# A feature-interaction kernel: Gram products of two samples each, two to a pack, on halves of TensorE's columns

## The diff under test

A Gram product takes 2 samples (52 x 52). The two pairs of a pack write the partitions 0 to 51 and 64 to 115 of the same bank, which are two halves of TensorE's columns. `featT` is laid out in pairs. The last tile reads the same `featT`, with one product per sample (26 x 26) on four quarters of the columns, so `feat_last`, its clearing and the two copies into it go away. `gram` has a region for each of the two tiles of a group, and a copy into it waits for the stores of the group before, no longer for those of the tile before. The splits of late table pieces and the one-hots of group 1 change places in group 0, and two warming products go. In the tail the transfers `last_gram` to `x1` are dealt out anew over the three queues, the splits of the tile before come behind the last Gram copies, and the scaling of `h2` goes from ScalarE to VectorE.

```diff
-GRAM_M = PACK * PAIR_G
-ROWS = 32
-LAST_M = (PACK - 1) * ROWS + PAIR_G
+HALVES = 2
+PER_HALF = PACK // HALVES
+ROWS = 128 // HALVES
+GRAM_M = PER_HALF * PAIR_G
+
+LAST_ROWS = 128 // PACK
+GRAM_ROWS = (HALVES - 1) * ROWS + GRAM_M
...
-        featT = sb("featT", [128, SLOTS * GMM, FEATURES, PACK])
-        gram_all = sb("gram", [GRAM_M, PACK * PAIR_G * GMM])
-        gram = gram_all[:, :].rearrange("p (j g k) -> p j g k", j=PACK, g=PAIR_G)
+        featT = sb("featT", [128, SLOTS * GMM * HALVES, FEATURES, PER_HALF])
+        gram = sb("gram", [GRAM_ROWS, SLOTS, PER_HALF, PAIR_G, GMM])
         with ExitStack() as ctx2:
-            feat_last = under("feat_last", [128, TILE, ROWS])
             last_gram = under("last_gram", [PAIR_G, PAIR_G, TILE])
...
         def features(f, n, b=None):
 
-            packs = slice(0, SLOTS * GMM) if b is None else slice(b * GMM, (b + 1) * GMM)
-            return featT[:, packs, f:f + n, :].rearrange("d m f j -> d f m j")
-
-        def last_features(f, n):
-            return feat_last[:, :, f:f + n].rearrange("d s f -> d f s")
+            pairs = TILE // PER_HALF
+            m = slice(0, SLOTS * pairs) if b is None else slice(b * pairs, (b + 1) * pairs)
+            return featT[:, m, f:f + n, :].rearrange("d m f i -> d f m i")
...
-            if (q, b) == (LAST, 1):
-                return last_features(1 + i * PER_BANK, k), src.rearrange("d (f s) -> d f s", f=k)
-            return features(1 + i * PER_BANK, k, b), src.rearrange("d (f m j) -> d f m j", f=k, j=PACK)
+            return features(1 + i * PER_BANK, k, b), src.rearrange("d (f m i) -> d f m i", f=k, i=PER_HALF)
...
         def gram_copy(b, c):
             n = b * CHUNKS + c
-            src = ps_g[n % 2][0:GRAM_M, :, 0:GRAM_M].rearrange("p k (g j) -> p j g k", j=PACK)
-            return gram[:, :, :, c * CHUNK:(c + 1) * CHUNK], src
+            src = ps_g[n % 2][0:GRAM_ROWS, :, 0:GRAM_M].rearrange("p k (g i) -> p i g k", i=PER_HALF)
+            return gram[:, b, :, :, c * CHUNK:(c + 1) * CHUNK], src
...
         def last_gram_copy(c, s):
             at = s * GMM + c * CHUNK
-            src = ps_g[c % 2][s * ROWS:s * ROWS + PAIR_G, :, s * PAIR_G:(s + 1) * PAIR_G]
+            src = ps_g[c % 2][s * LAST_ROWS:s * LAST_ROWS + PAIR_G, :, 0:PAIR_G]
             return last_gram[:, :, at:at + CHUNK], src.rearrange("f k g -> f g k")
...
         def stored_block(q, b, j):
 
-            return scratch[q % 2, :, :, b * TILE + j * GMM:b * TILE + (j + 1) * GMM], gram[j:GRAM_M:PACK, j, :, :]
+            at = b * TILE + j * GMM
+            first, i = j // PER_HALF * ROWS, j % PER_HALF
+            return scratch[q % 2, :, :, at:at + GMM], gram[first + i:first + GRAM_M:PER_HALF, b, i, :, :]
...
-            for kt in range(PAIR_KT):
-                sp.dma_start(*last_block(*KT_BLOCKS[kt][0])).then_inc(last_x1_packed[1][kt], 16)
+            for kt, move in ((0, KT_BLOCKS[0][1]), (0, KT_BLOCKS[0][2]), (1, KT_BLOCKS[1][1]), (2, KT_BLOCKS[2][2])):
+                sp.dma_start(*last_block(*move)).then_inc(last_x1_packed[1][kt], 16)
...
             pool.wait_ge(last_gram_copied[0], CHUNKS)
             pool.wait_ge(last_gram_copied[1], CHUNKS)
-            pool.dma_start(*last_block(*KT_BLOCKS[0][1])).then_inc(last_x1_pool[0], 16)
             for kt in range(PAIR_KT):
-                pool.dma_start(*last_block(*KT_BLOCKS[kt][2])).then_inc(last_x1_pool[kt], 16)
+                pool.dma_start(*last_block(*KT_BLOCKS[kt][0])).then_inc(last_x1_pool[kt], 16)
...
                     nc.tensor.matmul(ps_g[buffer][:, CHUNK - 1, :], ident[:, :], ident[:, :], start=True, stop=True)
 
+            def gram_products(buffer, first):
+
+                for k in range(CHUNK):
+                    for h in range(HALVES):
+                        m, rows = (first + k) * HALVES + h, slice(h * ROWS, h * ROWS + GRAM_M)
+                        last = nc.tensor.matmul(ps_g[buffer][rows, k, 0:GRAM_M],
+                                                featT[:, m, 0:PAIR_G, :].rearrange("d f i -> d (f i)"),
+                                                featT[:, m, 1:FEATURES, :], start=True, stop=True)
+                return last
+
+            def last_gram_products(c):
+
+                for k in range(CHUNK):
+                    for j in range(PACK):
+                        m, i = (GMM + c * CHUNK + k) * HALVES + j // PER_HALF, j % PER_HALF
+                        rows = slice(j * LAST_ROWS, j * LAST_ROWS + PAIR_G)
+                        last = nc.tensor.matmul(ps_g[c % 2][rows, k, 0:PAIR_G], featT[:, m, 0:PAIR_G, i],
+                                                featT[:, m, 1:FEATURES, i], start=True, stop=True)
+                return last
+
             def gram_chunk(q, b, c):
                 n = b * CHUNKS + c
                 if n >= 2:
 
                     pe.wait_ge(gram_copied, SLOTS * CHUNKS * q + n - 1)
-                for k in range(CHUNK):
-                    m = b * GMM + c * CHUNK + k
-                    last = nc.tensor.matmul(ps_g[n % 2][0:GRAM_M, k, 0:GRAM_M],
-                                            featT[:, m, 0:PAIR_G, :].rearrange("d f j -> d (f j)"),
-                                            featT[:, m, 1:FEATURES, :], start=True, stop=True)
-                last.then_inc(gram_made, 1)
+                gram_products(n % 2, b * GMM + c * CHUNK).then_inc(gram_made, 1)
 
             def last_gram_chunk(c):
                 if c >= 2:
                     pe.wait_ge(last_gram_copied[1], c - 1)
                 else:
                     pe.wait_ge(gram_copied, SLOTS * CHUNKS * LAST + CHUNKS + c - 1)
-                for k in range(CHUNK):
-                    s = (c * CHUNK + k) * PACK
-                    rows = feat_last[:, s:s + PACK, :].rearrange("d s f -> d (s f)")[:, 0:LAST_M]
-                    last = nc.tensor.matmul(ps_g[c % 2][0:LAST_M, k, 0:GRAM_M], rows,
-                                            feat_last[:, s:s + PACK, 1:FEATURES], start=True, stop=True)
-                last.then_inc(gram_made, 1)
+                last_gram_products(c).then_inc(gram_made, 1)
 
             def split_products(out, w_high, w_low, x_high, x_low, first, final):
...
             spread_ids(2)
-            keep_busy(2, 0)
...
-                if q == LAST:
-
-                    dve.wait_ge(onehot_used, ONEHOTS_AT[GROUPS])
-                    nc.vector.memset(feat_last[:, :, FEATURES:ROWS], 0.0).then_inc(last_features_made, 1)
+
+            nc.vector.tensor_copy(ps_rows, row_id_int[:, :]).then_inc(rows_placed, 1)
+            make_onehot(1, 0)
+            copy_transposes(0, 0)
+            split_late_table(0)
+            make_onehot(1, 1)
+            split_late_table(1)
+            for i in range(1, len(BATCHES[0])):
+                copy_transposes(0, i)
+            split_late_table(2)
+            make_onehot(1, 2)
+            split_late_table(3)
+            split_dense(0)
...
             for m in range(2, M1):
                 split_h1(LAST - 1, m)
             split_dense(LAST)
-            for c in range(CHUNKS - 1):
+
+            dve.wait_ge(onehot_used, ONEHOTS_AT[GROUPS])
+            for c in range(CHUNKS):
                 copy_last_gram(c)
-            split_last_x1(0, tile_cols(0), slice(0, PAIR_KT))
-            copy_last_gram(CHUNKS - 1)
 
             dve.wait_ge(vectors_loaded, 32)
             for m in range(M2):
                 dve.wait_ge(h2_made, M2 * (LAST - 1) + m + 1)
                 nc.vector.tensor_scalar(h2[:, m, :], h_bank(m), b2_sb[:, m:m + 1], 0.0, op0=ALU.add, op1=ALU.max)\
                     .then_inc(h2_copied, 1)
+            dve.wait_ge(h2_copied, M2 * LAST)
+            nc.vector.tensor_scalar(h2_part[:, :], h2[:, 0, :], w3_sb[:, 0:1], None, op0=ALU.mult)\
+                .then_inc(h2_scaled, 1)
             sum_h2(LAST - 1)
+            split_last_x1(0, tile_cols(0), slice(0, PAIR_KT))
...
             def copy_first_half(q):
                 act.wait_ge(dense_loaded, 16 * (q + 1))
-                nc.scalar.activation(featT[:, :, 0, :].rearrange("d (b k) j -> d b k j", b=SLOTS),
-                                     x1[:, PAIR_KT, :].rearrange("d (b j k) -> d b k j", b=SLOTS, j=PACK),
-                                     ACT.Copy).then_inc(dense_copied, 1)
+                for h in range(HALVES):
+                    src = x1[:, PAIR_KT, :].rearrange("d (b h i k) -> d b h i k", b=SLOTS, h=HALVES, i=PER_HALF)
+                    last = nc.scalar.activation(
+                        featT[:, h::HALVES, 0, :].rearrange("d (b k) i -> d b k i", b=SLOTS),
+                        src[:, :, h, :, :].rearrange("d b i k -> d b k i"), ACT.Copy)
+                last.then_inc(dense_copied, 1)
...
+                if q == 0:
+                    split_late_table(0)
...
             def copy_gram(q, b, c):
                 act.wait_ge(gram_made, CHUNKS * (SLOTS * q + b) + c + 1)
-                if c == 0 and (q, b) != (0, 0):
-
```

(79 more changed lines are left out.)

## The program it belongs to

```python
def reference(r_dense_features, ids, tbl_0, ..., tbl_25, W_top1, b_top1, W_top2, b_top2, W_top3):
    e = jnp.stack([tbl_0[ids[:, 0]], ..., tbl_25[ids[:, 25]]], axis=1)      # 2048 x 26 x 128
    combined = jnp.concatenate([r_dense_features[:, None, :], e], axis=1)   # 2048 x 27 x 128
    interactions = jnp.einsum('bfd,bgd->bfg', combined, combined)           # 2048 x 27 x 27
    iu, ju = jnp.triu_indices(27, k=1)
    z = interactions[:, iu, ju]                                             # 351 products
    h = jnp.concatenate([z, r_dense_features], axis=1)
    h = jnp.maximum(h @ W_top1 + b_top1, 0.0)                               # 479 -> 512
    h = jnp.maximum(h @ W_top2 + b_top2, 0.0)                               # 512 -> 256
    return h @ W_top3
```

## The kernel as it stood

| | before |
|---|---|
| time, median of 3 runs | 375.92 us (374.85 to 375.96) |
| the profiled execution: its time / its span | 375.91 us / 374.0 us |
| TensorE matmul busy | 356.5 us, 95% of the span |
| TensorE weight load busy | 348.6 us, 93% |
| VectorE / ScalarE busy | 240.9 us / 161.1 us |
| GpSimd busy | 256.1 us, 68% |
| DMA | 42.63 MB, mean 114 GB/s |
| granted TensorE clock | 1.00 over the whole span |

### Profiler output for the unedited kernel

One profiled execution on the slowest core, in us unless ns is written; L12 is line 12 of the kernel. 1 busy time (PEld: TensorE's weight loads), 2 busy tenths in 40 slices (PEclk: granted clock), 3 DMA queues, 4 the chain that ended last, 5 costly groups with the idle time before them and its releaser, 6 DMA issues.

```text
span 374.0 us, 7605 instructions
## 1 busy us (share of the span) xinstructions
PE 356.5 (95%) x3150; PEld 348.6 (93%) x3150; DVE 240.9 (64%) x214; ACT 161.1 (43%) x277; POOL 256.1 (68%) x278
## 2 busy tenths in 40 slices
PE   6968798999999999999999999999999999999987
PEld 5857798889999999999999999999999999999976
DVE  7699349973499346981499336972499247964542
ACT  2667655546342344225253344335342335234532
POOL 5777777777774777757774777777777777777220
PEclk9999999999999999999999999999999999999999
DMA  7998543434542542425424642444534542432310
GB/s 195 252 250 243 187 87 90 103 97 156 106 83 77 195 89 70 97 68 184 98 67 89 198 86 72 93 127 143 108 75 101 187 88 70 98 89 58 56 22 4
DMA packets 59200, 42.63 MB, mean 114 GB/s; under 512 B 47403, under 2 KB 52255, under 8 KB 58271
## 3 DMA queue, kind: packets, MB, share of 16 engines
q1 hardware_dynamic: 48239, 24.36, 26.3%
q0 software_dynamic: 8752, 17.43, 17.5%
q10 hardware_dynamic: 2176, 0.36, 0.6%
HBM read 36.73 MB, written 5.20 MB: 112 GB/s over the span
## 4 chain that ended last, share of the span: by engine, by line
PE 85%; DVE 4%; DMA 4%; issue 3%; ACT 2%; SPq 2%; POOL 0%; ACTq 0%; POOLq 0%; DVEq 0%
PE ps_g L483 34%; PE ps_g L532 23%; PE ps_t L499 7%; PE ps_m L551 5%; PE ps_m L552 5%; PE ps_m L553 5%; DMA gram_dram<-gram 2%; DVE onehot L717 2%; PE ps_g L479 2%; PE ps_g L523 1%; PE ps_m L452 1%; SPq L399 1%; DMA x<-last_gram 1%; DVE w_low L772 1%; ACT gram L941 1%
## 5 line engine op out<-in xcount | busy, mean ns | idle before, releaser
L430 POOL DMA_INDIRECT emb<-in_tbl_dram,ids_all x264 | 251.1, 951 | 92.9 <-issue 77.7
L717 DVE TENSOR_TENSOR onehot<-ids_by_table,ps_m 128x2048 fp32r<-128x2048 int32 x66 | 147.2, 2281 | 16.3 <-ACT h L982 12.8
L483 PE MATMUL ps_g<-onehot,table_high 125*128 125x256 f32 x592 | 144.5, 285 | 6.1 <-issue 4.8
L483 PE MATMUL ps_g<-onehot,table_low 125*128 125x256 f32 x592 | 140.6, 280 | 0.0
L483 PEld LDWEIGHTS ps_g<-onehot,table_high 125*128 125x128 f32 x592 | 111.1, 188 | 8.3 <-issue 6.0
L483 PEld LDWEIGHTS ps_g<-onehot,table_low 125*128 125x128 f32 x592 | 111.7, 189 | 0.0
L532 PE MATMUL ps_g<-featT 128*104 128x104 f32 x960 | 91.0, 255 | 3.7 <-ACT featT L889 2.3
L532 PEld LDWEIGHTS ps_g<-featT 128*104 128x104 f32 x960 | 89.6, 172 | 4.7 <-issue 3.0
L941 ACT ACTIVATE gram<-ps_g 104x832 f32<-104x832 f32 x60 | 51.6, 863 | 39.7 <-PE ps_g L532 37.6
L889 ACT ACTIVATE featT<-ps_g 128x512 f32<-128x512 f32 (+1 forms) x40 | 22.9, 573 | 62.2 <-PE ps_g L483 62.2
L499 PE MATMUL ps_t<-ident,emb 128*128 128x128 f32 x264 | 40.8, 273 | 0.4 <-DVE featT L728 0.4
(11 more groups left out here) (83 smaller groups left out, 292.3 us busy)
## 6 DMA issues: line engine op xcount, KB each, us to landing
gram_dram<-gram SPq DMA_DIRECT2D x58, 84.5 KB
ids_by_table<-in_ids_t_dram SPq DMA_DIRECT2D x4, 1152.0 KB
table_raw<-in_tbl_dram SPq DMA_DIRECT2D x10, 448.0 KB
emb<-in_tbl_dram,ids_all POOLq DMA_INDIRECT x264
ids_by_table<-in_ids_t_dram SPq DMA_DIRECT2D x3, 1280.0 KB
w_raw<-in_W_top_dram SPq DMA_DIRECT2D x1, 1024.0 KB, 23.3
x<-in_dense_t_dram SPq DMA_DIRECT2D x7, 128.0 KB
x<-gram_dram SPq DMA_DIRECT2D x7, 78.0 KB
```

Of the source, the lines that this page charges most:

```text
L430: pool.indirect_dma_start(out=emb[:, slot, k, :], out_offset=None, in_=tables[GATHERED_TABLES[f]][:, :], in_offset=bass.IndirectOffsetOnAx ...
L483: last = nc.tensor.matmul(onehot_rows(q, i, 1), part[:, table, dims], rows[:, k, :], start=(k == 0 and part is table_high), stop=(k == OH_ ...
L717: nc.vector.tensor_tensor(onehot[:, n % ONEHOT_BUFS, :, :], ids_at.unsqueeze(1).to_broadcast(shape), rows_at.unsqueeze(2).to_broadcast(sha ...
```

## Measured

The kernel now needs 2.8% less time.

The changed kernel takes 365.25 us (median of 4 runs, 363.13 to 366.10) against 375.38 us before (4 runs, 374.81 to 375.96): ratio 0.9722, 95% interval 0.9692 to 0.9753. The profiled execution took 364.98 us with a span of 363.1 us, 10.9 us less than the span before.

What follows compares the result with a forecast made beforehand. TensorE looked like the bound with GpSimd's gathers right behind, capping the gain at its waits: 375.9 - 11.0 (waits) - 1.0 (splits and copies) = 363.9 us, a little less if transfers help; predicted 363.5 us, range 360 to 370 us.

Steps and rivals of the forecast that it cites:

- a gain in the Gram products stops at GpSimd's waits for transposes: GpSimd's row of 264 gathers: they go no faster, so only its 13.4 us of waits for TensorE can shrink.
- 11.0 us had been forecast: GpSimd's eight waits: 13.4 us less 0.30 us of issue each, so the last gather starts at about 333.6 us.
- the two halves of the columns work at once: Gram products of 15 ordinary tiles: 3 to 4 us a tile instead of 6.1 us, some 35 us less.
- The step that failed: the tail: Behind the last gather: stretches as before, ending in 16 us of transfers and layers, about 1 us less in all.
- a little less if the dealt-out transfers help: Last transfers to x1: the new deal over the queues might bring slightly less than 363.9 us; no separate size given.
- 1 us of gain: Around the last Gram copies: the earlier tile's splits move away and copies into padded features go, about 1 us less.
- the 2.4 us from the last gather to the last transpose: Tail: last transpose ran 2.4 us behind the last gather's issue end, about a landing's need, so nothing is lost there.
- The way to the other side: Gram products: halves don't overlap, 128 records at 55 ns make 7.0 us a tile, 390 us; slower by over 0.3%: 0.10.

Runs made afterwards that it cites:

- the later five: The changed kernel unaltered, run again as reference beside the one kept busy on the same chip: 365.93 us, ratio to before 0.9736.
- the kernel kept busy: Changed kernel plus seven identity products on TensorE before the wait for the last x1: 365.56 us, against 365.93 us without them on the same chip.
- ten one-hot tables: Changed kernel with 10 one-hot tables in all eight groups, 8 gathers fewer and 4 one-hot products more: 360.70 us, ratio to before 0.9589.

## Afterwards

### Why the prediction was right, and where a term was off

**Which engine bounds it.** The prediction said that GpSimd's gathers stand right behind TensorE, and that a gain in the Gram products stops at GpSimd's waits for transposes. That is what happened. The main cause of the measured 10.1 us is that GpSimd no longer waits for TensorE to free the slots of its gathers. Before, GpSimd issued 264 gathers 1.25 us apart and waited 13.4 us for TensorE, of which 11.0 us were more than the ordinary 0.30 us between two gathers; after, nothing was left of these 11.0 us (1.2 us in four waits of 0.30 us), and its last gather started at 333.31 us instead of 344.62 us, 11.3 us earlier, where 11.0 us had been forecast. A part of it would have come without the new products: with the reordering alone the last gather started 2.2 us earlier.

**What frees TensorE.** The forecast was that the two halves of the columns work at once and a tile takes 3 to 4 us instead of 6.1 us, some 35 us less in all. Measured: 3.5 us a tile, 38.6 us less over 15 tiles. That it is the place on two halves, and not the narrower product by itself, was shown by putting both products of a pack on the same half: a record (one entry of the trace; a product leaves two) took 50 ns instead of 27 ns, GpSimd waited 12.0 us again and the kernel took 380.2 us. Whether the streams of the two products run at once, or the weight load of one runs under the stream of the other, no run separates. The Trainium skill, "TensorE: Matmul & The Clock Gate", section "Part 3: Packing small matmuls — row/col tiling", says that products whose outputs lie in different column groups run concurrently, and gives 2.38 times for three products of 32 columns that stream 512; the trace agrees as to the gain, with 50 / 27 = 1.9 times for two.

**Why 38.6 us of TensorE time became 10.** The rest went off the critical path. With the change, TensorE waits 9.5 us for gathers that haven't landed, and the chain that ended last, 85% TensorE before, runs through GpSimd for 29% of the span and through the pauses between instructions, in good part those between gathers, for 16%. Taking 8 gathers away and giving TensorE 4 one-hot lookups more brought the kernel to a median of 360.7 us, from 365.25 us. That kernel also showed how near the two engines now lie: in its profile the last gather started 7.7 us earlier, of which 2.3 us reached the end of the span.

**The parts that were not the Gram products.** The new order of the first group and of the tail, without the new products and their layout, took 376.5 us, 1.3 us more than the kernel before on the same chip. By themselves they gain nothing: what they bring ahead of the tail, the new deal of the last transfers and the half clock behind it take back. The new products without them weren't run.

**The step that failed: the tail.** The prediction took the last stretch, from the last Gram copy to the end, as 16 us like before, "a little less if the dealt-out transfers help", and gave the stretch ahead of it 1 us of gain. The stretch ahead, from the end of the last gather to the last Gram copy, gained 2.6 us (12.4 to 9.8 us): the last tile's products took 4.9 us with the waits between them instead of 7.0 us, and the last copy ended 1.0 us behind them instead of 1.5 us. The prediction had priced the faster products for the 15 ordinary tiles only. Its remark that the 2.4 us from the last gather to the last transpose are about what a landing needs was off too: where TensorE did wait for a batch of gathers, near the end of the changed kernel, the batch was there 1.7 us behind the end of its last gather on GpSimd, and the last transpose, which didn't wait, still came 2.3 us behind its gather. The last stretch lost 3.0 us (16.0 to 19.0). Two things make up most of it. The three largest blocks, 30 to 39 KB, now leave from GpSimd's queue and land 4.0 to 4.6 us after their issue, where its four small ones took 2.2 to 2.9 us before; with the old deal put back the first split of the last input comes 4.2 us behind the last copy instead of 5.4 us, so the dealt-out transfers cost 1.2 us where they were hoped to help. And the longer wait leaves TensorE idle for 1.85 us, behind which the granted clock was 0.50 for some 3.5 us; kept busy in that wait it stayed at 1.00, and the blocks behind it took 4.0 us instead of 5.5 us, though the medians of five runs each differed by 0.4 us only. With the old deal, which shortens the wait to 0.6 us, the clock stayed up too in the profiled execution, and the last stretch was 16.5 us. Against the forecast these are two misses, -1.6 and +3.0 us; the first hides half of the second, and that is luck. Without it the kernel would have taken some 3.4 us more than the predicted 363.5 us, instead of 1.75 us.

**The way to the other side.** The fear was that the halves don't overlap, a tile takes 7.0 us and the kernel 390 us. On two halves a tile takes 3.5 us. Forced onto one half, the kernel took 380 us, since a record took 50 ns there and not the 55 ns assumed (6.4 us a tile, 4.9 us more than before over the 15 tiles), and the last tile stayed on quarters.

### What to carry to other kernels

Before pricing a gain on the busiest engine, look for the engine whose work is a row of equal pieces with no gap but its issue, and take its waits for the busy engine, less the ordinary gap, as the ceiling of the gain in that row: here they were 11.0 us, and 38.6 us of saved TensorE time, with the reordering, moved the last gather by 11.3 us. Small products that can't fill the array's columns are worth placing side by side; here the output partitions alone, 0 to 51 and 64 to 115 instead of 0 to 51 twice, made it 27 ns instead of 50 ns a record. Behind such a gain, price anew the ends of the row: a wait that was covered before can become an idle stretch of TensorE, and the one in front of the last layers was followed here by half the clock.

### What the runs showed of the hardware

- Two 52-column products on different halves: 27 ns a record; on the same half: 50 ns. Their weight loads, on the same rows of the array, didn't keep them apart: they too came 49.7 us / 1920 = 26 ns apart.
- On quarters the gain is smaller than the columns suggest. One half of the last tile is 128 records of 26 columns, in 1.30 to 1.74 us over the profiles, so 10 to 14 ns a record. A pack leaves eight such records, 81 to 109 ns, where on halves it leaves four of 27 ns, 109 ns. How long a record of 26 columns takes with nothing beside it wasn't measured. The Trainium skill, "TensorEngine Tiling (Array Packing)", section "Instruction Overhead", says that a product that streams 1 column lasts as long as one that streams 60; the trace agrees in direction, as twice as many places for products of half the width and stream gained at most about a quarter of the time.
- The granted clock fell to 0.50 behind idle stretches of TensorE of 1.76 and 1.85 us in front of the last layers, but stayed at 1.00 in one profile of the changed kernel behind one of 2.54 us, the wait for the gathers at 334.66 us, and with the old deal behind one of 2.96 us in that place; in the kernel kept busy it was 0.50 behind one of 2.52 us there. The length of the idle stretch alone doesn't tell it.
- Without any change to the kernel, its runs lay between 363.1 and 367.5 us. In its first four runs the order of the times is that of the mean granted clock, from 363.13 us at 0.991 to 366.10 us at 0.983, and so it is with ten one-hot tables, from 357.82 us at 0.999 to 362.60 us at 0.985; in the later five it isn't (365.14 us at 0.979, 367.49 us at 0.981). Two profiles of the changed kernel differ in where the clock was low: behind the last wait in both, and besides that from 47 to 50 us and 292 to 296 us in the first, from 210 to 213 us and 332 to 340 us in the second.
